# Slot numbers of a graph layer: a TensorE matmul with 256 on the diagonal, and ScalarE in VectorE's place

## The edit

TensorE adds a second matmul to each of the two counts, with weights `away_b` that hold 256 on the diagonal, so that a neighbour's entry in `pv` is 256 plus its number and any other stays below. ScalarE then reads `pv`, subtracts 256 and writes the slot numbers; entries without a neighbour come out negative, and equal none of the constants. ScalarE also writes the three shifts, spread over the second graph, and the lanes' slot numbers. VectorE has none of these left. Each of the last eight picks stands one place earlier, the last at (3, 7) in place of (4, 3). In ScalarE's list `empty_slots` now stands before `copy_h_t`, and `number_slots` follows after it.

```diff
@@ -54,10 +54,11 @@
     NA = len(BY_ACT)
     ND = len(BY_DVE)
     PICK_ORDER = (0, 1, 2, 3, 6, -6, -3, 4, 5, 8)
-    PICK_AT = ((1, 5), (1, 7), (2, 1), (2, 3), (2, 5), (2, 7), (3, 1), (3, 3), (3, 7), (4, 3))
+    PICK_AT = ((1, 5), (1, 7), (1, 8), (2, 1), (2, 3), (2, 5), (2, 7), (3, 1), (3, 3), (3, 7))
     PICKS = len(PICK_ORDER)
     OC = (N - BASE) // CS
     FAR = -64.0
+    AWAY = 256.0
     ADDS = 9
     CONSTS = 17 + OC
     TOP = 2.0 ** -13
@@ -78,6 +79,7 @@
         below = sb("below", [P, P], F32)
         ident_b = sb("ident_b", [P, P], BF16)
         minus_b = sb("minus_b", [P, P], BF16)
+        away_b = sb("away_b", [P, P], BF16)
         ones_b = sb("ones_b", [P, P], BF16)
         lane_b = sb("lane_b", [P, N], BF16)
         node = sb("node", [P, 1], F32)
@@ -378,7 +380,7 @@
         def _(act):
             def copy_mask_t(n):
                 act.wait_ge(mask_t_ready, n + 1)
-                wait(act, slot_done, n)
+                wait(act, rank_ready, n)
                 nc.scalar.activation(mask_t[:], pv[:, 0:G * N], ACT.Copy).then_inc(mask_t_done, 1)
 
             def copy_lane_t(n, p):
@@ -388,8 +390,24 @@
 
             def copy_mask_l(n):
                 act.wait_ge(mask_l_ready, n + 1)
-                wait(act, slot_l_done, n)
+                wait(act, rank_l_ready, n)
                 nc.scalar.activation(mask_l[:], pv[:, 0:G * N], ACT.Copy).then_inc(mask_l_done, 1)
+
+            def number_slots(n, p):
+                act.wait_ge(rank_ready, n + 1)
+                wait(act, picked, PICKS * (n - 1))
+                wait(act, o_step, G * (OC + 1) * (n - 1))
+                nc.scalar.activation(slot[p][:, 0], pv[:, 0:G * N], ACT.Copy, bias=-AWAY).then_inc(slot_done, 1)
+
+            def shift_slots(n, p, s):
+
+                act.wait_ge(slot_done, n + 1)
+                nc.scalar.activation(slot[p][:, s], slot[p][:, 0], ACT.Copy, bias=-float(s)).then_inc(slots_done, 1)
+
+            def number_lane_slots(n):
+                act.wait_ge(rank_l_ready, n + 1)
+                wait(act, lanes_picked, CS * n)
+                nc.scalar.activation(slot_l[:], pv[:, 0:G * N], ACT.Copy, bias=-AWAY).then_inc(slot_l_done, 1)
 
             def set_u(b, q, c):
 
@@ -462,8 +480,11 @@
 
             nc.scalar.preload_act_table(ACT.Sqrt)
             act.wait_ge(pool_const, CONSTS)
-            act.wait_ge(const, 11)
+            act.wait_ge(const, 12)
             copy_mask_t(0)
+            number_slots(0, 0)
+            for s in range(1, CS):
+                shift_slots(0, 0, s)
             act.wait_ge(scale_done, 1)
             copy_x_t(0, 0, 0)
             high_part(0, 0)
@@ -484,15 +505,23 @@
                         copy_mask_l(0)
                     take_relu(b, 1)
                     if isinstance(b, int) and b == 0:
+                        number_lane_slots(0)
+                    if isinstance(b, int) and b == 0:
                         copy_w_ut()
                     if more:
                         if gi + 1 == G:
                             act.wait_ge(scale_done, n + 2)
                         copy_x_t(b + 1, p_next, gi_next)
                     set_u(b, q, 4)
+                    if later and gi == 1:
+                        shift_slots(n + 1, 1 - p, 1)
                     set_u(b, q, 5)
                     if more:
                         high_part(b + 1, 1 - q)
+                    if later and gi == 1:
+                        shift_slots(n + 1, 1 - p, 2)
+                    if later and gi == 1:
+                        shift_slots(n + 1, 1 - p, 3)
                     take_relu(b, 5)
                     if more:
                         low_part(b + 1, 1 - q)
@@ -510,10 +539,14 @@
                     take_relu(b, 7)
                     if more:
                         set_u(b + 1, 1 - q, 1)
+                    if more:
+                        empty_slots(b + 1, 1 - q, p_next, gi_next, n if gi_next else n + 1)
                     if after:
                         copy_h_t(b - 1)
-                    if more:
-                        empty_slots(b + 1, 1 - q, p_next, gi_next, n if gi_next else n + 1)
+                    if later and gi == 0:
+                        number_slots(n + 1, 1 - p)
+                    if later and gi == 3:
+                        number_lane_slots(n + 1)
                     if known_above(b, 1):
                         normalise(b - 2, q)
 
@@ -532,6 +565,7 @@
             nc.vector.tensor_copy(ident_b[:], ident[:]).then_inc(const, 1)
             nc.vector.tensor_copy(below_b[:], below[:]).then_inc(const, 1)
             nc.vector.tensor_scalar(minus_b[:], ident[:], -1.0, None, ALU.mult).then_inc(const, 1)
+            nc.vector.tensor_scalar(away_b[:], ident[:], AWAY, None, ALU.mult).then_inc(const, 1)
             dve.wait_ge(s_w, 96)
             nc.vector.tensor_tensor(w_uv[0:F, 0:H], w1a[:], w1b[:], ALU.add).then_inc(const, 1)
             nc.vector.tensor_scalar(w_uv[0:F, H:2 * H], w1b[:], -1.0, None, ALU.mult).then_inc(const, 1)
@@ -540,7 +574,7 @@
             nc.vector.tensor_scalar(quarter_b[:], ident[:], 1.0 / CS, None, ALU.mult).then_inc(const, 1)
             nc.vector.tensor_scalar(centre[0:F], ident[0:F, 0:F], 0.5, -0.5 / F, ALU.mult, ALU.add).then_inc(const, 1)
             nc.vector.memset(centre[F:F + 1], 0.0).then_inc(const, 1)
-            dve.wait_ge(const, 11)
+            dve.wait_ge(const, 12)
 
             nc.vector.tensor_reduce(pad[0:F + 1, 0:1], w_uv[:], AX.X, ALU.max,
                                     apply_absolute_value=True).then_inc(w_max_s, 1)
@@ -599,18 +633,6 @@
                 with nc.allow_low_precision(reason="whole numbers up to OC"):
                     nc.vector.tensor_reduce(lanes_b[:], above[:], AX.X, ALU.add).then_inc(counted, 1)
 
-            def number_slots(n, p):
-                dve.wait_ge(rank_ready, n + 1)
-                dve.wait_ge(mask_t_done, n + 1)
-                nc.vector.tensor_tensor(slot[p][:, 0], pv[:, 0:G * N], mask_t[:], ALU.mult).then_inc(slot_done, 1)
-
-            def shift_slots(n, p):
-
-                dve.wait_ge(slot_done, n + 1)
-                for s in range(1, CS):
-                    nc.vector.tensor_scalar(slot[p][:, s], slot[p][:, 0], -float(s), None,
-                                            ALU.add).then_inc(slots_done, 1)
-
             def place_lanes(n, p):
 
                 dve.wait_ge(place_ready, n + 1)
@@ -641,11 +663,6 @@
                 nc.vector.tensor_scalar(lane[p][:].rearrange("p g j -> p (g j)"), pv[:, 0:G * N], node[:], None,
                                         ALU.is_equal).then_inc(lane_done, 1)
 
-            def number_lane_slots(n):
-                dve.wait_ge(rank_l_ready, n + 1)
-                dve.wait_ge(mask_l_done, n + 1)
-                nc.vector.tensor_tensor(slot_l[:], pv[:, 0:G * N], mask_l[:], ALU.mult).then_inc(slot_l_done, 1)
-
             def pick_lanes(n, p):
                 dve.wait_ge(slot_l_done, n + 1)
                 for s in range(CS):
@@ -746,9 +763,7 @@
             make_mask(0, 0)
             count_lanes(0, 0)
             size_of_x(0, 0)
-            number_slots(0, 0)
             power_of_two(0)
-            shift_slots(0, 0)
             place_lanes(0, 0)
             copy_scale(0, 0)
             compare_lanes(0)
@@ -782,10 +797,6 @@
                             count_lanes(n + 1, 1 - p)
                         if later and (gi, c) == (0, 6):
                             power_of_two(n + 1)
-                        if later and (gi, c) == (0, 8):
-                            number_slots(n + 1, 1 - p)
-                        if later and (gi, c) == (1, 2):
-                            shift_slots(n + 1, 1 - p)
                         if later and (gi, c) == (1, 4):
                             place_lanes(n + 1, 1 - p)
                             copy_scale(n + 1, 1 - p)
@@ -796,8 +807,6 @@
                             pick_lanes(n, p)
                         if isinstance(b, int) and b == 0 and c < 3:
                             pick_next(0, 0, PICK_ORDER[7 + c])
-                            if c == 0:
-                                number_lane_slots(0)
                             if c == 2:
                                 pick_lanes(0, 0)
                         elif gi == 0 and known_above(b, 0) and pick_step(G, c) is not None:
@@ -805,8 +814,6 @@
                         if later and pick_step(gi, c) is not None:
                             pick_next(n + 1, 1 - p, pick_step(gi, c))
                     beyond(b, q, p, gi)
-                    if later and gi == 3:
-                        number_lane_slots(n + 1)
 
             for_batches(dve, batch)
             take_z(B - 2, 0, 1, G - 2)
@@ -827,7 +834,8 @@
 
             def count_neighbours(n):
                 pe.wait_ge(mask_t_done, n + 1)
-                pe.matmul(pv[:, 0:G * N], below_b[:], mask_t[:], start=True, stop=True).then_inc(rank_ready, 1)
```

(5 more changed lines are left out.)

## The computation

```python
mask = (adj > 0.0).astype(x.dtype)
W1a, W1b = (W1[:F], W1[F:])
xj_proj = x @ W1a
diff = x[:, :, None, :] - x[:, None, :, :]
h = jax.nn.relu(xj_proj[:, :, None, :] + diff @ W1b + b1)
hm = jnp.einsum('bjkh,bjk->bjh', h, mask)
deg = jnp.sum(mask, axis=-1)
out = layernorm(x + hm @ W2 + deg[..., None] * b2)
```

## Baseline

| | |
|---|---|
| median of 3 runs | 1565.73 us (1563.86 to 1566.97) |
| profiled execution | 1563.59 us, its span 1561.8 us |
| granted TensorE clock | 0.996 |
| busy: TensorE, VectorE, GpSimd, ScalarE | 87%, 86%, 80%, 76% |
| chain that ended last | PE 33%, issue 29%, DVE 21%, ACT 12% |
| VectorE idle ahead of the first sum of a graph | 92.4 us, of it 68.7 us for `empty` |

### Profiler output for the unedited kernel

The page is one execution under the profiler, slowest core; times in us unless marked ns, Lnnn a source line. Parts: engine busy times, 40 slices in busy tenths (PEclk is TensorE's granted clock), DMA queues, the critical chain, the costliest instruction groups (busy, mean ns, idle before and its releaser), DMA issues.

```text
span 1561.8 us, 43519 instructions
## 1 busy us (share of the span) xinstructions
PE 1362.5 (87%) x13263; PEld 1153.6 (74%) x13263; DVE 1342.1 (86%) x2293; ACT 1186.5 (76%) x2402; POOL 1251.3 (80%) x1229
## 2 busy tenths in 40 slices
PE   5888888888888888889889888898988888898887
PEld 3777777777777777777777777777777777777776
DVE  6899888988888898889888889888898888899874
ACT  3777777777777777777778777777777777777776
POOL 2877888878888778887888888788887888878786
PEclk9999999999999999999999999999999999999998
DMA  1000000000000000000000000000000000000000
GB/s 31 7 14 12 15 14 15 7 11 14 15 14 8 12 14 14 14 12 11 10 15 15 14 8 12 13 14 15 15 7 11 14 15 14 8 15 10 8 5 7
DMA packets 52778, 19.46 MB, mean 12 GB/s; under 512 B 36099, under 2 KB 52612, under 8 KB 52612
## 3 DMA queue, kind: packets, MB, share of 16 engines
q1 hardware_dynamic: 52612, 16.94, 4.3%
HBM read 12.73 MB, written 4.19 MB: 11 GB/s over the span
## 4 chain that ended last, share of the span: by engine, by line
PE 33%; issue 29%; DVE 21%; ACT 12%; POOL 2%; DVEq 1%; ACTq 1%; SPq 0%; DMA 0%; POOLq 0%
PE D L934 16%; DVE run L674 10%; ACT relu L414 4%; PE pa L910 3%; ACT D L407 3%; DVE relu L691 3%; PE D L925 3%; PE D L944 2%; ACT empty L438 2%; ACT h_t L448 1%; DVE pick L657 1%; PE pa L894 1%; PE pa L908 1%; DVE degree L593 1%; DVE z L714 1%
## 5 line engine op out<-in xcount | busy, mean ns | idle before, releaser
L934 PE MATMUL D<-uv,pick 128*128 128x192 f16 x8192 | 824.5, 247 | 119.6 <-ACT D L407 91.3
L934 PEld LDWEIGHTS D<-uv,pick 128*128 128x128 bf16 x8192 | 681.1, 99 | 239.6 <-ACT D L407 124.9
L407 ACT ACTIVATE D<-minus_u 128x768 f32<-128x768 f32 x640 | 519.8, 813 | 201.7 <-DVE relu L691 100.9
L674 DVE SCALAR_TENSOR_TENSOR run<-D,run 128x768 f32<-128x768 f32 x512 | 485.5, 948 | 25.2 <-PE D L934 22.0
L414 ACT ACTIVATE relu<-D 128x768 f32<-128x768 f32 x384 | 309.1, 805 | 127.7 <-PE D L934 109.2
L343 POOL TENSOR_TENSOR total<-total,relu 128x384 f32<-128x384 f32 x256 | 282.9, 1126 | 90.8 <-ACT relu L414 85.2
L337 POOL TENSOR_TENSOR total<-relu 128x384 f32<-128x384 f32 x256 | 284.2, 1131 | 88.6 <-DVE relu L691 82.6
L657 DVE TENSOR_SCALAR pick<-slot 128x2048 bf16<-128x2048 bf16 x256 | 240.6, 941 | 0.0
L674 DVE SCALAR_TENSOR_TENSOR run<-D,empty 128x768 f32<-128x768 f32 x128 | 122.4, 957 | 92.4 <-ACT empty L438 68.7
L350 POOL TENSOR_TENSOR half_l<-relu 128x384 f32<-128x384 f32 x128 | 128.0, 1000 | 77.0 <-ACT relu L414 73.9
L345 POOL TENSOR_TENSOR half<-total 128x384 f32<-128x384 f32 x128 | 181.6, 1419 | 10.0
(11 more groups left out here) (144 smaller groups left out, 1790.9 us busy)
## 6 DMA issues: line engine op xcount, KB each, us to landing
adj_in<-in_adj_dram SPq DMA_DIRECT2D x32, 256.0 KB, 2.9
x_in<-in_x_dram SPq DMA_DIRECT2D x32, 128.0 KB, 2.2
out_dram<-y SPq DMA_DIRECT2D x128, 32.0 KB, 1.5
w1a<-in_L_gnn_W_dram SPq DMA_DIRECT2D x1, 48.0 KB
w1b<-in_L_gnn_W_dram SPq DMA_DIRECT2D x1, 48.0 KB
w_top<-in_L_gnn_W_dram SPq DMA_DIRECT2D x1, 24.0 KB
w_low<-in_L_gnn_W_dram SPq DMA_DIRECT2D x1, 24.0 KB
w_uv<-in_L_gnn_b_dram SPq DMA_DIRECT2D x1, 0.8 KB
```

The source lines that it names most:

```text
L407: nc.scalar.activation(D[buffer(c)][:, :, 0:H], minus_u[q][:].unsqueeze(1).to_broadcast([P, CS, H]), ACT.Copy, scale=-1.0).then_inc(u_set, 1)
L674: return nc.vector.scalar_tensor_tensor(out=run[q][:], in0=D[buffer(c)][:, :, 0:H], scalar=0.0, in1=with_, op0=ALU.max, op1=op)
L934: last = pe.matmul(d[:, PER_BANK * k + s, 0:H], one_hot, uv[q][:, t, H:2 * H], start=False, stop=not alone and s == PER_BANK - 1 and t == ...
```

## Expected

No engine was taken as full; a chain passing between TensorE, VectorE and ScalarE sets the end. Terms of 0.6 + 0.6 - 0.4 - 0.2 = 0.6 us per batch, 19 us over 32, gave 1546 us, range 1525 to 1567.

## On the chip

Faster: a run takes 3.7% less time than it did.

The changed kernel takes 1507.75 us (1505.59 to 1510.68, four runs) against 1565.83 us beside it: the ratio is 0.9632, with a 95% interval of 0.962 to 0.9645.

The account below looks back on a forecast made before the run.

Parts of the forecast that it names:

- the shifts were counted as worth nothing: Three shifts of 552 ns leave VectorE in each batch; no gain on the chain was counted for taking them off.
- The work taken off VectorE: Two numbering products and three shifts per batch: about 3.0 us, or 96 us over the run, mostly not on the chain.
- `empty` ahead of `h_t`: ScalarE's new order saves 0.3 us in each of two graphs of a batch where VectorE is dense, 0.6 us in all.
- The last pick out of the first graph: On VectorE, the pick held the next sum back by 0.61 us; moving it gains 0.6 us per batch.
- ScalarE's added passes: 0.6 us before the second graph's first relu and 1.7 us of shifts, against 1.4 us idle: 0.1 to 0.3 us back.
- The two added matmuls: On TensorE where it carries the chain, at least half of each 379 ns matmul is paid: 0.4 us back per batch.
- The other side: ScalarE becomes late in the second graph, both matmuls paid whole: 0.5 us per batch lost, about 1580 us; slower, chance 0.15.

## Looking back

### Why the forecast had the side right and the size wrong

**The main cause.** VectorE had a backlog in the second graph of each batch, and the three shifts of the slot numbers stood in it. With the shifts alone moved to ScalarE, and nothing else changed, the kernel went from 1564.7 to 1509.06 us, ratio 0.965; the whole change gives 0.9632. The second graph then took 10.61 instead of 12.35 us, as the mean over graphs 8 to 119. Put back on VectorE in the changed kernel, the shifts cost 38 us. The whole change has 11.47 us there, because it also puts a third pick into that graph, which costs it 0.84 us.

**The step that failed: the shifts were counted as worth nothing.** The forecast took 3.0 us per batch of work off VectorE and said that most of it was not on the chain; its sum had a cost for the shifts on ScalarE and no gain for taking them off VectorE, and that gain measured 55.6 us. In a second graph of the kernel before, the chain names TensorE from about 809 to 816.84 us and then the sum on VectorE:

```profile
815.95 0.21 PE pv L853
816.16 0.68 PE D L934 x8
816.84 0.03 issue
816.86 0.04 DVEq L684
816.90 0.96 DVE run L674
```

But the matmuls that end at 816.84 us are those of chunk 8, while the sum at 816.90 us takes chunk 6, whose matmuls began at 813.81 us and took 0.82 us, so it was complete at 814.63 us. VectorE's own list has a pick that runs to the start of that sum, and no idle time since the graph's second sum. So the chain put a hand-over there that wasn't one; the sum was 2.27 us late through VectorE's own queue. With the shifts moved, the same sum came 0.64 us after its chunk. Its lateness went on: ScalarE wrote the next graph's u only after it (1.47 us idle), and TensorE stood still for this u (0.84 us here; over the run its idle time ahead of such chunks was 119.6 us, and 58.4 us in the changed kernel).

The side came out right for a cause that the sum did not hold, and that is luck in part: its two gains, the order and the last pick, measured 10 and 6 us in the changed kernel, and the order alone was a loss.

**Why 1.5 us of shifts gave 1.7 us.** In the kernel before, VectorE began the shifts at 810.96 us and the sum behind them at 812.38 us, so they held it back by 1.42 us. The pick ahead of the late sum took 1.50 us, and 0.69 us with the shifts moved. This is no chance of one graph: in all 28 second graphs among graphs 8 to 119 it took 1.48 to 1.50 us before, and 0.68 to 0.69 us with the shifts moved. GpSimd's list before has this at the time of the slow pick:

```profile
814.90 2.95 POOL L343 TENSOR_TENSOR total<-total,relu 128x384 f32<-128x384 f32 x2 [1.58 <-ACT relu L414]
```

The slow pick (815.49 us) began inside this pair of additions, which were slow too, 2.95 us; with the shifts alone moved the pick began at 783.53 us, before GpSimd's pair at 783.75 us, and was done in 0.69 us. Together 1.42 + 0.81 us, less the 0.16 and 0.37 us that VectorE now waits for TensorE, make 1.7 us; the mean over graphs 8 to 119 is 1.74. The Trainium skill, "Perfetto Trace Analysis", section "Optimizing Scalar/DVE Operations", says that ScalarE can take work from a saturated VectorE, and that VectorE and GpSimd share a read port of SBUF which some VectorE operations hold exclusively. The trace agrees in both: the three shifts cost 632 ns each on ScalarE against about 550 on VectorE and still gained 55.6 us, and the slow pick and the pair of additions coincide (1.50 for 0.69 us, 2.95 for 2.28 us). That it is this port was not isolated here.

**The work taken off VectorE: its sum was too high.** The forecast had 96 us. The passes taken off had 91 us in the kernel before, but VectorE's busy time fell only from 1342.1 to 1279.6 us: other passes got longer, the comparisons of the picks from 941 to 969 ns among them.

**`empty` ahead of `h_t`: right on its own wait, wrong on the end.** The forecast wanted 0.6 us per batch, 19 us, from ending the wait for `empty`. Done alone, the order took that wait from 68.7 to 47.4 us, and made the kernel 0.34% slower: 23 us less waiting ahead of the first sum, 21 us more of VectorE's busy time. In the changed kernel, undoing it costs 10 us. A part's worth depended on what else was late.

**The last pick out of the first graph: its price where it went was left out.** The forecast counted 0.61 us per batch, 20 us. With the picks put back at their old places the kernel was 6 us slower: 0.20 us of the first graph, 0.09 of the third and 0.73 of the fourth, less the 0.84 us that a third pick costs the second graph, where it stands right ahead of the next graph's first sum.

**ScalarE's added passes: no loss to be seen.** The forecast took 0.2 us per batch back. ScalarE ran 11.37 of the 11.48 us of a second graph, and is on the chain there, but no measured loss came of it: with only the shifts moved, the graph got shorter by more than the shifts' own length, and with all of ScalarE's added passes in place and the picks at their old places it took 10.63 us.

**The two added matmuls: not measured by themselves.** The forecast took 0.4 us per batch back. Undone together with the move of the numbering, the kernel was 14.5 us slower, all of it at the fourth graph; so numbering on ScalarE with the matmuls is a gain in this kernel, not a cost, but the matmuls' own price is not separated.

**The other side.** ScalarE as the late engine, about 1580 us, did not come. Its 0.5 us per batch also keeps both gains in full: 0.9 us of ScalarE's passes and 0.76 us of matmuls against 1.2 us. With the 0.6 us of the last pick lost, as its words say, the same terms give 1.1 us per batch, about 1600 us.

### What to carry to other kernels

Where the chain names an engine ahead of a late instruction, look at which piece of work that instruction needs, and when that piece was complete; if the engine's own list is without a gap since then, it is a backlog, and work taken from it can pay in full, as it did here. Count a moved pass at the place it leaves and at the place it goes to, in the stretch that each stands in. A reordering that only shortens one wait can be worth nothing, or less, until the backlog behind it is gone: take the backlog first.

### What the runs showed of the hardware

- The same pick of 2048 bf16 elements per partition on VectorE took 0.69 us with GpSimd idle at its start and 1.50 us inside a pair of GpSimd's additions, and that pair took 2.95 us, where it took 2.28 us with the pick begun ahead of it. Over whole runs the mean of a pick went from 922 ns (shifts alone moved) to 995 ns (shifts back on VectorE) with the same 256 picks: the placing of passes changes their length.
- Two kernels with the same work on VectorE, apart only in the order of two passes of ScalarE, had 1342.1 (old order) and 1363.1 us (new order) of busy time on it; two others that differ in the same way had 1290.6 (old) and 1279.6 us (new).
- Where the loop turns back TensorE waited with no semaphore named: 1.19 to 1.78 us before, 1.07 to 1.60 us after, and with the numbers back on VectorE 2.70 to 3.16 us in most turns (1.26 and 1.81 us in two). Nothing here explains the difference.
